# State-space block: a reordered item, and five of sixteen first products on GpSimd

### What is the reference?

```python
dt = softplus(einsum('blr,er->ble', dt, dt_proj_w) + dt_proj_b)
A = -exp(A_log)
def step(h, inp):
    dt_t, B_t, C_t, x_t = inp
    dA = exp(dt_t[:, :, None] * A)
    h = dA * h + (dt_t * x_t)[:, :, None] * B_t[:, None, :]
    y = einsum('bds,bs->bd', h, C_t)
    return (h, y)
y = ys + xc * D_param
y = y * silu(z)
return einsum('bld,od->blo', y, out_proj_w)
```

### Which lines change?

Five first products of an item (states 0, 1, 2, 7, 8) are on GpSimd, made three steps ahead, and eleven on VectorE, by a table of steps. The cap of the softplus's small part, a minimum on VectorE (L903), becomes a Relu and an exponential on ScalarE. The scratch of its polynomial moves from DTX to YZ. The first half of the next convolution goes to the end of the window before; the D term goes from the start of the sum over states to step 9; z, dbc, the dt projections and their ScalarE work come one step earlier except in the fourth item, and the norms' and projections' pieces are placed anew. The norm's reciprocal root for L919 is written to PSUM (LP) in place of SBUF (RS).

```diff
-POOL_U = (0, 1, 3, 5, 7, 9)
+POOL_U = (0, 1, 2, 7, 8)
 NP_U = len(POOL_U)
 ND_U = NS - NP_U
+U_LEAD = 3
+AHEAD = ((), (), (3,), (4, 5), (6,), (), (), (9,), (10,), (11,), (12,), (13,), (14,), (15,), (), ())
+AHEAD_LATE = ((), (), (3,), (4,), (5, 6), (), (), (9,), (10,), (11,), (12,), (13,), (14,), (15,), (), ())
...
-        def out_step(j):
-
-            return 9 if j in (1, 2) else 7
+        def late(j):
+
+            return 1 if j == 3 else 0
...
             def state_sum(tile, n, first=False):
 
                 i, s = n // NS, n % NS
-                if s == 0:
-                    if not first:
-                        pe.wait_ge(yz_ready, tile * ITEMS + i)
-                    for h in range(NH):
-                        mm(YP[:, h, :], DD[:, h, :], XC[:, i % 2, h, :], start=True, stop=False)
+                if s == 0 and not first:
+                    pe.wait_ge(yz_ready, tile * ITEMS + i)
                 pe.wait_ge(g_ready, tile * STEPS + n + 1)
                 for h in range(NH):
-                    last = mm(YP[:, h, :], EYE[:, :], G[:, slot(n), h, :], start=False, stop=(s == NS - 1))
+                    last = mm(YP[:, h, :], EYE[:, :], G[:, slot(n), h, :], start=(s == 0), stop=(s == NS - 1))
                 last.then_inc(g_summed, 1)
+
+            def d_term(i):
+
+                for h in range(NH):
+                    mm(YP[:, h, :], DD[:, h, :], XC[:, i % 2, h, :], start=False, stop=False)
...
+            def xi_first(tile, i):
+                pe.wait_ge(xn_ready, tile * ITEMS + i + 1)
+                xi_half(tile, i, 0)
+
+            def xi_second(tile, w, first, ln2):
+                j = w % ITEMS
+                ahead = tile + w // ITEMS
+                if j in (0, 2) and not first:
+                    pe.wait_ge(yb_ready, tile * ITEMS + w - 1)
+                if j == 1 and ln2:
+                    pe.wait_ge(log2_ready, ahead)
+                if j == 2 and ln2:
+                    pe.wait_ge(final_ready, (ahead - 1) * NCH + NCH)
+                if j == 3:
+                    pe.wait_ge(scaled1, ahead + 2)
+                xi_half(tile, w + 1, 1)
...
             def window(tile, w, first=False, front=True, ln1=True, ln2=True):
 
                 j = w % ITEMS
+                d = late(j)
                 ahead = tile + w // ITEMS
...
+                    if s < 2 and not first:
+                        state_sum(tile, n - 2)
                     if front:
-                        if s == 0:
+                        if s == 0 and d:
                             front_left(tile, w)
-                            pe.wait_ge(xn_ready, tile * ITEMS + w + 2)
-                            xi_half(tile, w + 1, 0)
-                        if s == 1:
-                            if j in (0, 2) and not first:
-                                pe.wait_ge(yb_ready, tile * ITEMS + w - 1)
-                            if j == 1 and ln2:
-                                pe.wait_ge(log2_ready, ahead)
-                            if j == 3:
-                                pe.wait_ge(log1_ready, ahead + 2)
-                            xi_half(tile, w + 1, 1)
-                        if s == 3:
+                            xi_first(tile, w + 1)
+                        if s == d:
+                            xi_second(tile, w, first, ln2)
+                        if s == 2 + d:
                             z_both(tile, w + 1)
-                        if s == 5:
+                        if s == 4 + d:
                             dbc(tile, w + 1)
-                        if s == 6:
+                        if s == 5 + d:
                             dt_proj(tile, w + 1, 0)
-                        if s == 8:
+                        if s == 6 + d:
                             dt_proj(tile, w + 1, 1)
+                    if s == 4 + d and not first:
+                        out_proj(tile, w - 1)
+                    if s == 9:
+                        d_term(w)
...
-                    if s > 1 or not first:
+                    if front and s == NS - 1 and j != 2:
+                        front_left(tile, w + 1)
+                        xi_first(tile, w + 2)
+                    if s > 1:
                         state_sum(tile, n - 2, first=first and s == 2)
...
             def dt_exp(tile, i):
                 act.wait_ge(relu_ready, tile * (2 * ITEMS) + 2 * i + 2)
-                act.activation(EM[:, :, :], EM[:, :, :], ACT.Exp, scale=-1.0).then_inc(e_ready, 1)
+                act.activation(EX[:, :, :], EM[:, :, :], ACT.Exp, scale=-1.0).then_inc(e_ready, 1)
+
+            def dt_small(tile, i):
+
+                act.activation(EM[:, :, :], EM[:, :, :], ACT.Relu, bias=LOGSMALL[:, 0:1]).then_inc(capped, 1)
+                act.wait_ge(capped, tile * ITEMS + i + 1)
+                act.activation(EM[:, :, :], EM[:, :, :], ACT.Exp, scale=-1.0,
+                               bias=LOGSMALL[:, 0:1]).then_inc(small_ready, 1)
 
             def dt_excess(tile, i):
                 act.wait_ge(e_ready, tile * ITEMS + i + 1)
-                act.activation(EX[:, :, :], EM[:, :, :], ACT.Relu, bias=NSMALL).then_inc(excess_ready, 1)
+                act.activation(EX[:, :, :], EX[:, :, :], ACT.Relu, bias=NSMALL).then_inc(excess_ready, 1)
 
             def dt_log(tile, i):
                 act.wait_ge(excess_ready, tile * ITEMS + i + 1)
@@ -676,8 +706,8 @@
 
                 act.wait_ge(small_ready, tile * ITEMS + i + 1)
                 if not first:
-                    act.wait_ge(u_pool, tile * (NP_U * ITEMS) + NP_U * i)
-                act.activation(DTX[:, :, :], EM[:, :, :], ACT.Square, bias=CUBE_SHIFT, scale=CUBE).then_inc(square_ready, 1)
+                    act.wait_ge(out_ready, tile * ITEMS + (i - 1))
+                act.activation(YZ[:, :, :], EM[:, :, :], ACT.Square, bias=CUBE_SHIFT, scale=CUBE).then_inc(square_ready, 1)
...
-            def rstd(var, log, done, v):
+            def rstd(dst, var, log, done, v):
                 act.wait_ge(var, v)
                 act.activation(RS[:, :], LP[:, :], ACT.Ln, bias=EPSC[:, 0:1]).then_inc(log, 1)
                 act.wait_ge(log, v)
-                act.activation(RS[:, :], RS[:, :], ACT.Exp, scale=-0.5).then_inc(done, 1)
+                act.activation(dst, RS[:, :], ACT.Exp, scale=-0.5).then_inc(done, 1)
...
                     if front:
-                        if s == 2:
+                        if s == 1 + d:
                             xi_copy(tile, w + 1, 0)
-                        if s == 3:
+                        if s == 2 + d:
                             xi_copy(tile, w + 1, 1)
-                        if s == 4:
+                        if s == 3 + d:
                             if not first:
                                 act.wait_ge(yz_ready, tile * ITEMS + w)
                             silus(tile, w + 1)
-                        if s == 6:
+                        if s == 5 + d:
                             rows_copy(tile, w + 1)
-                        if s == 7:
+                        if s == 6 + d:
                             dt_split(tile, w + 1, 0)
-                        if s == 8:
+                        if s == 7 + d:
                             dt_split(tile, w + 1, 1)
                             dt_exp(tile, w + 1)
-                        if s == 9:
+                        if s == 8 + d:
                             dt_excess(tile, w + 1)
-                        if s == 10:
                             dt_log(tile, w + 1)
-                            dt_square(tile, w + 1)
-                        if s == 11:
+                        if s == 9 + d:
                             dt_large(tile, w + 1)
-                        if s == (6 if j == 2 else 13):
+                            dt_small(tile, w + 1)
+                        if s == 10 + d:
+                            dt_square(tile, w + 1, first=first)
+                        if s == 12:
                             if j == 0 and ln2:
                                 act.wait_ge(cen2_ready, ahead)
                             skip_term(tile, w + 1)
-                        if s == 14:
+                        if s == 13 + d:
                             dtx_copy(tile, w + 1)
-                    if j == 0 and ln2 and s == 13:
+                    if j == 0 and ln2 and s == 11:
                         square(cen2_ready, sq2_ready, ahead)
-                    if j == 1 and ln2 and s == 0:
-                        rstd(var2_ready, log2_ready, rstd2_ready, ahead)
+                    if j == 0 and ln2 and s == 15:
+                        rstd(RS[:, :], var2_ready, log2_ready, rstd2_ready, ahead)
...
-            def make_ahead(tile, n, first=False, front=True):
-
-                if front or (n + 2) // NS == n // NS:
-                    make_u(tile, n + 2, first=first)
+            def make_ahead(tile, n, j, first=False):
+
+                s = n % NS
+                for m in (AHEAD_LATE if late(j) else AHEAD)[s]:
```

(87 more changed lines are left out.)

11 lines of the change are left out of this document (5 added, 6 removed).

### What does the profiler show before the change?

The page is one execution under the profiler, slowest core; times in us unless marked ns, Lnnn a source line. Parts: engine busy times, 40 slices in busy tenths (PEclk is TensorE's granted clock), DMA queues, the critical chain, the costliest instruction groups (busy, mean ns, idle before and its releaser), DMA issues.

```text
span 18121.3 us, 159160 instructions
## 1 busy us (share of the span) xinstructions
PE 14746.6 (81%) x30720; PEld 5850.1 (32%) x30720; DVE 15022.4 (83%) x13131; ACT 10780.9 (59%) x18036; POOL 15765.8 (87%) x6524
## 2 busy tenths in 40 slices
PE   6888878888788887888878888788887888878887
PEld 2333333333333333333333333333333333333333
DVE  7888868888688886888868888688886888868888
ACT  4666646665466664666546665466654666556665
POOL 5999969999699996999969999699996999969998
PEclk8999989999899998999989999899998999989999
DMA  3444434444344443444434444344443444434443
GB/s 131 143 148 151 148 110 142 149 151 148 111 142 149 150 147 111 144 149 149 147 111 144 149 148 147 113 144 148 148 147 113 145 147 149 146 113 144 145 147 131
DMA packets 739067, 2535.98 MB, mean 140 GB/s; under 512 B 77240, under 2 KB 78016, under 8 KB 721728
## 3 DMA queue, kind: packets, MB, share of 16 engines
q1 hardware_dynamic: 738112, 2527.45, 41.3%
HBM read 2376.15 MB, written 150.99 MB: 139 GB/s over the span
## 4 chain that ended last, share of the span: by engine, by line
PE 36%; issue 24%; DVE 19%; POOL 15%; ACT 5%; DVEq 1%; DMA 0%; POOLq 0%; ACTq 0%
PE FL L365 18%; PE YP L365 18%; DVE RING L887 11%; POOL RING L1171 6%; POOL RING L1158 4%; DVE RING L868 3%; POOL ITEM L1185 2%; POOL ITEM L1181 2%; DVE YZ L893 1%; POOL ITEM L1176 1%; DVE LV L913 1%; ACT DA L626 1%; DVE ST L933 1%; ACT LS L714 1%; ACT EM L656 1%
## 5 line engine op out<-in xcount | busy, mean ns | idle before, releaser
L887 DVE TENSOR_TENSOR_SCAN RING<-DA,HS,RING 128x512 f32<-128x512 f32 x8192 | 9977.5, 1264 | 1480.8 <-ACT DA L626 1088.3
L1171 POOL TENSOR_TENSOR RING<-RING,CS 128x1024 f32<-128x1024 f32 x4096 | 9938.0, 2439 | 1110.3 <-DVE RING L887 1100.7
L365 PE MATMUL YP<-RING,EYE 128*128 128x512 f32 x16384 | 8443.1, 645 | 1677.7 <-POOL RING L1171 1676.8
L626 ACT ACTIVATE DA<-ITEM,AN 128x512 f32<-128x512 f32 x8192 | 5559.0, 687 | 5159.9 <-DVE RING L887 5146.3
L365 PEld LDWEIGHTS YP<-RING,EYE 128*128 128x128 f32 x16384 | 3191.1, 203 | 6624.8 <-issue 3705.9
L1158 POOL TENSOR_TENSOR RING<-ITEM,BS 128x1024 f32<-128x1024 f32 x1536 | 3734.3, 2431 | 1.1
L868 DVE TENSOR_TENSOR RING<-DTP,BS 128x1024 f32<-128x1024 f32 x2560 | 3083.0, 1204 | 322.9 <-issue 256.2
L365 PE MATMUL FL<-XN,WC 128*128 128x512 f32 x4096 | 1886.3, 604 | 94.6 <-ACT XN L704 83.2
L1176 POOL TENSOR_TENSOR ITEM<-ITEM,EX 128x1024 f32<-128x1024 f32 x256 | 601.0, 2348 | 1046.3 <-ACT EX L673 1046.3
L365 PE MATMUL FL<-LS,WP 128*128 128x512 f32 x2048 | 1071.2, 659 | 319.4 <-DVE YB L899 270.6
L365 PEld LDWEIGHTS FL<-XN,WC 128*128 128x128 f32 x4096 | 792.3, 195 | 1152.0 <-issue 1011.8
(11 more groups left out here) (119 smaller groups left out, 10121.3 us busy)
## 6 DMA issues: line engine op xcount, KB each, us to landing
BS<-bc_rows SPq DMA_DIRECT2D x2048, 512.0 KB, 4.9
CS<-bc_rows SPq DMA_DIRECT2D x2048, 512.0 KB, 3.5
XR<-in_x SPq DMA_DIRECT2D x128, 1024.0 KB, 7.3
x_slices<-XR SPq DMA_DIRECT2D x64, 1024.0 KB, 8.0
XR<-x_slices SPq DMA_DIRECT2D x64, 1024.0 KB, 7.4
out<-XR SPq DMA_DIRECT2D x64, 1024.0 KB, 7.8
ITEM<-in_wqkv SPq DMA_DIRECT2D x24, 1024.0 KB, 5.6
bc_rows<-ROWS SPq DMA_DIRECT2D x256, 64.0 KB, 4.5
```

Source lines behind the costliest of these rows:

```text
L365: return pe.matmul(*a, **k)
L626: act.activation(DA[:, h, :], DT[:, i % 2, h, :], ACT.Exp, scale=AN[:, h, s:s + 1]).then_inc(dA_ready, 1)
L887: dve.tensor_tensor_scan(H[:, slot(n), h, :], DA[:, h, :], U[:, slot(n), h, :], HS[:, i % ITEMS, h, s:s + 1], ALU.mult, ALU.add).then_inc( ...
L1171: pool.tensor_tensor(G[:, slot(n)], H[:, slot(n)], CS[:, s % C_ROWS, :].unsqueeze(1).broadcast_to([P, NH, T]), ALU.mult).then_inc(g_ready, 1)
```

### What were the times without the change?

| | before |
|---|---|
| median of 3 runs | 18126.95 us (18125.56 to 18134.58) |
| profiled execution, its own time | 18123.12 us |
| its span | 18121.3 us |
| mean granted TensorE clock | 0.92 |
| TensorE matmul busy | 14746.6 us (81%) |
| VectorE busy | 15022.4 us (83%) |
| ScalarE busy | 10780.9 us (59%) |
| GpSimd busy | 15765.8 us (87%) |
| idle of VectorE before the scans | 1480.8 us, of which 1088.3 us ended with ScalarE's DA |
| idle of GpSimd before the second products | 1110.3 us, of which 1100.7 us ended with VectorE's scans |

### What was expected?

GpSimd and VectorE in turn set the end; with VectorE's work unchanged, all gain comes from waits: about 2.4 us a window, 614 us over 256 windows, 18127 less 614 is 17513. Predicted 17510 us, likely 17150 to 17900.

### Did it help?

New time over old: 0.9534, so faster.

The changed kernel takes 17285.01 us (median of 4 runs, 17281.15 to 17291.95) against 18129.76 us for the kernel before (18125.56 to 18134.58): a ratio of 0.9534, with a 95% interval of 0.9518 to 0.9551. It is 845 us faster.

A forecast was written before the change was run, and what follows sets the result against it.

The forecast's parts named there:

- The term of VectorE's waits: All of the gain must come out of waits, about 2.4 us a window, 614 us over 256 windows.
- most of the 1.5 us behind GpSimd's first product: VectorE's scans: GpSimd's lead of three steps and lighter load should end most of this 1.5 us wait a window.
- about 1 us of the 4.2 us behind ScalarE's decay: VectorE's scans: double first products on VectorE and the earlier front should cover about 1 us of this wait.
- a few tenths at the gate: A few tenths of a us a window gained at the gate, part of the 2.4 us.
- The lighter load of GpSimd: One 2.4 us first product leaves GpSimd, whose work falls from about 61.6 to about 59 us a window.
- GpSimd's 4.6 us a window before the second products: GpSimd idles 126.9 us before second products in an 1820 us stretch, 4.6 us a window.
- VectorE's work: Stays at 58.3 us a window: gains a 1.2 us product, loses the 0.67 us minimum and 0.5 us of scaling.
- The scaling: On VectorE, once in four windows, falls from 4.33 us towards 2.26 us with PSUM operand, 0.5 us a window.
- The rival for slower: ScalarE's added pair between two decays delays DA 2.9 us a window; about 18250 us; chance of slower 0.10.

### Why the forecast of 17510 us held, and where its steps missed

**The main cause is the new order and what comes with it, not the moved product.** All of the change but the moved product, with six first products on GpSimd as before, took 17457.55 us, 680 us less than the kernel before; the product moved in the new order brought the other 173 us (526 us less work on GpSimd, of which 364 us came back as idle time); moved in the old order it cost 84 us (18221.11 us against 18137.27). Read by GpSimd, the 680 us are 269 us of shorter products (15765.8 to 15496.8 us busy) and 410 us less idle time. The shorter products come from VectorE's operations beside them: 113 us in the first products, as VectorE's scaling reads its root from PSUM, and 168 us in the second ones, of which 94 us appear also when the cap alone leaves VectorE. The idle time fell by 459 us in steps 9 and 10 and by 175 us at the loop's jump, and rose in other steps.

Why in steps 9 and 10? An item's window, its sixteen steps, has two kinds of stretches. From step 11 to step 8 of the next window GpSimd has softplus work and first products beside its second products, and in the kernel before it runs there nearly without a gap (but at the loop's jump). In steps 9 and 10 it has only second products, 2.36 us each, follows VectorE, which needs about 3.6 us a step (two scans of 1.26 us and a first product of 1.2 us), and waits: 805 us over the run of the kernel before. With the new order and six products this is 346 us. In its first three items GpSimd's softplus work starts behind step 9 in place of step 10, the cap is off VectorE, and the skip's addition went from step 8 or 10 to step 6, though the first item got a centring in step 9. How much each of these pieces brings was not separated. Two parts of the change were tried alone: with the root written to SBUF again the changed kernel took 17447.51 us, 162 us more, and with a 1 MB load issued later the kernel before took 17984.36 us, 153 us less. With GpSimd's softplus work alone put one step later, the changed kernel took 17783.31 us, 498 us more.

**Work counts where the engine that it leaves is the later one.** Four runs bear on it. With a copy in place of the SiLU function and without its two table loads, 1.28 us each, ScalarE's block between two decays is 2.57 us shorter; this left the kernel before at 18115.49 us (ratio 0.9993), although the scans' wait for the decay fell by 424 us: GpSimd's waits did not move. In the changed kernel the same edit brought 89 us (17195.91 us), and GpSimd's wait before the second products fell by 95 us, in steps 7 and 8 of the fourth item. Two operations more on ScalarE at step 9, with one less on VectorE, cost 279 us (18407.08 us): GpSimd's wait in steps 9 and 10 rose from 805 to 1084 us, its idle time as a whole by 376 us, and its products took 87 us less. A first product fewer on GpSimd took 602 us of work off it in the old order, and its wait rose by 674 us.

**The term of VectorE's waits: too small, and for the wrong reason.** The forecast took 2.4 us a window from waits of VectorE: most of the 1.5 us behind GpSimd's first product, about 1 us of the 4.2 us behind ScalarE's decay, and a few tenths at the gate (the product of the summed states with the gate, L893 before, L927 after). Measured over the whole run: the wait for the first product fell by 112 us, 0.44 us a window (350.5 to 238.1); that for the decay by 560 us, 2.2 us a window (1088.3 to 528.7); that at the gate did not fall but rose by 253 us, 1.0 us a window (282.5 to 535.6). Together the three give 1.6 us. The lighter load of GpSimd, which the forecast named for the first of them, did nothing for it: in the new order that wait is 241.2 us with six products on GpSimd and 238.1 us with five, and in the old order it rose from 350.5 to 365.4 us. And a wait that shrinks is no gain by itself: without the SiLU function the decay's wait in the kernel before fell by 1.7 us a window, and nothing was gained. The step that failed is the reading of VectorE's waits as the place where the time lies; GpSimd's 4.6 us a window before the second products, which the forecast lists, is not in its sum. So the forecast had the gain at 614 us where it is 845, and that this lay in the stated range of 17150 to 17900 us owes something to luck: two terms were too large, one too small, and one was missing.

**VectorE's work: right.** The forecast had it unchanged, one product more, less the cap and half of the scaling. It fell by 33 us, 0.1 us a window.

**The scaling: right in kind, too small.** Half a microsecond a window, 128 us, was counted, for VectorE alone. With the root in SBUF again the changed kernel took 17447.51 us, 162 us more, as the scaling grew by 78.6 us on VectorE and the first products beside it by 114.3 us on GpSimd. The forecast left GpSimd's part out, and the time rose by more than either engine's part alone. The Trainium skill, "SBUF — State Buffer", in "Who interferes with whom", says that a VectorE instruction with two SBUF inputs contends with a GpSimd instruction that reads SBUF. The trace agrees: beside such a scaling a first product took 4.41 us in place of 2.35 in the kernel before, and the scaling 4.33 us in place of the 2.29 us that it takes at 138.58 us, where no product of GpSimd runs:

```profile
7415.66 4.33 DVE L919 TENSOR_TENSOR LV<-LV,RS 128x2048 f32<-128x2048 f32 x1
7417.80 4.41 POOL L1158 TENSOR_TENSOR RING<-ITEM,BS 128x1024 f32<-128x1024 f32 x1
138.58 2.29 DVE L919 TENSOR_TENSOR LV<-LV,RS 128x2048 f32<-128x2048 f32 x1 [8.81 <-ACT RS L720]
```

**A term that was missing: the jump.** The forecast did not name VectorE's jump back at the loop's end, 256.2 us of idle time in 48 jumps. From the jump to the next instruction it took 5.9 us in the median of all, and 2.8 to 3.6 us in the last image. In the other images SyncE had issued a 1 MB load 1.4 to 2.7 us ahead of the jump; the last has no such load. With the load alone issued later, the kernel before took 17984.36 us, 153 us less. In the changed kernel the jump comes 1.3 to 2.3 us before the load, the next instruction follows 2.8 us behind it, and most of this passes under work that is already queued: 52.8 us of idle time are left, 203 us less. How many of these 203 us are part of the 845 was not tried; the 153 us are measured in the old order. The Trainium skill, "Runtime: NRT & Kernel Launch", section "Instruction fetch mechanics", says that a taken branch to code outside the window that the engine holds must fetch it by a DMA before it goes on. The trace agrees: each of the 48 jumps, in both kernels, has 2.7 us or more to the next instruction, and packets of 8192 bytes on the queue for instructions follow it. Behind the jump at 7616.4 us of the kernel before these start 2.0 and 4.5 us later, behind the one at 7551.1 us with the load issued later 1.8 and 2.0 us.

**The rival for slower was a real mechanism.** It said that ScalarE's added pair, beside another operation between two decays, delays the decay by an estimated 2.9 us in each window. In the old order just this happened: the scan of step 10 waited 1.0, 1.0, 2.6 and 0.1 us more in the four items, and the time rose by 279 us, with the cap gone from VectorE in the same run. In the new order the pair stands behind another operation as well, and the same scan waits 0.0 to 0.4 us; which piece of the order spares it was not tried.

### What carries over to other kernels?

Where two engines take turns as the later one, find the stretch in which each of them waits, by steps and not by sums: work taken off an engine outside its own stretch (602 us of products here) comes back as its wait (674 us). Here it paid to close the gaps of the busiest engine with side work before moving work off it: the moved product was a loss of 84 us in the old order and a gain of 173 us in the new one. Look at an engine's jump at a loop's end, and try large loads at another place than the few microseconds ahead of it.

### What did the hardware show that was not expected?

A 1 MB load issued 1.4 to 2.7 us ahead of a jump lengthens the time to the next instruction from 3.6 to 5.9 us (medians of the kernel before with the load later and as it was). Work that the engine has already queued when it meets the jump covers a part of this: in the changed kernel 2.8 us from jump to next instruction left 1.1 us of idle time in the mean.

A VectorE operation with both inputs in SBUF slows GpSimd's product beside it, and is slowed itself: the scaling takes 2.27 us in the mean with its second input in PSUM (changed kernel), 4.08 us with it in SBUF (kernel before; 4.3 us beside a GpSimd product, 2.29 us where none runs). The softplus polynomial, also with both inputs in SBUF, took 2.17 us in the mean in the kernel before, and the second product beside it 3.33 us in place of 2.36. The cap, a minimum with one input in SBUF, took 0.67 us, and the second product beside it 2.73 us in place of 2.36.
